# Windowed attention with queries and keys projected token-major, in steps of 128 tokens

**Profile.** How to read it: one execution, slowest core, us unless ns; L and a number is a source line. 1 busy time by engine, 2 the same in 40 slices (tenths; PEclk the granted TensorE clock), 3 DMA queues, 4 the chain that set the end, 5 groups by cost and what they waited for, 6 DMA issues and landing times.

```text
span 1003.2 us, 30517 instructions; the slowest of 8 cores (996.2 to 1003.2 us)
## 1 busy us (share of the span) xinstructions
PE 907.1 (90%) x11044; PEld 715.2 (71%) x11104; DVE 826.4 (82%) x2053; ACT 852.3 (85%) x1936; POOL 489.4 (49%) x463
## 2 busy tenths in 40 slices
PE   4899999999999999999867679999999999999995
PEld 3677877777777777777644457778777777777784
DVE  4899999999999999999714398798987987988982
ACT  3699999999999999999832369899999899999994
POOL 7456555546455546555500154455554544554530
PEclk9999999999999999999957799999999999999997
DMA  8220220130022022033200022032040220220000
GB/s 254 60 55 2 71 59 2 29 77 27 8 73 52 8 70 56 2 75 76 86 1 1 0 54 55 2 76 55 11 106 16 75 56 1 76 56 27 14 7 8
DMA packets 67411, 46.10 MB, mean 46 GB/s; under 512 B 52032, under 2 KB 55872, under 8 KB 67136
## 3 DMA queue, kind: packets, MB, share of 16 engines
q1 hardware_dynamic: 67264, 44.15, 17.6%
HBM read 37.67 MB, written 0.18 MB: 38 GB/s over the span
## 4 chain that ended last, share of the span: by engine, by line
PE 35%; ACT 30%; issue 16%; DVE 15%; POOL 2%; DMA 0%; ACTq 0%; DVEq 0%; POOLq 0%; SPq 0%
PE psum L567 6%; PE psum L428 5%; ACT band L847 4%; ACT band L832 4%; PE psum L594 3%; ACT khat L863 3%; PE psum L607 3%; PE psum L438 3%; ACT squares L868 2%; ACT L929 2%; DVE q_terms L1136 2%; PE psum L492 2%; PE psum L678 2%; ACT probs L886 2%; ACT heads_out L811 2%
## 5 line engine op out<-in xcount | busy, mean ns | idle before, releaser
L1375 POOL TENSOR_TENSOR probs<-probs,inv_sum 128x512 f32<-128x512 f32 (+1 forms) x96 | 90.0, 938 | 273.9 <-DVE inv_sum L1095 273.9
L567 PE MATMUL psum<-khat,q_rotated 128*32 128x256 f32 x2608 | 165.5, 381 | 5.3 <-ACT khat L863 3.7
L1383 POOL TENSOR_TENSOR k_rotated<-k_terms 128x512 f32<-128x512 f32 (+2 forms) x96 | 107.1, 1116 | 129.3 <-DVE k_terms L1136 129.3
L489 PE MATMUL psum<-xs,wqk_split 128*128 128x256 f32 (+2 forms) x384 | 120.4, 313 | 12.0 <-ACT xs L792 4.9
L1136 DVE SCALAR_TENSOR_TENSOR k_terms<-psum,vecs,rotary 128x512 f32<-128x512 f32 (+2 forms) x192 | 118.3, 657 | 8.0 <-ACT squares L868 6.9
L567 PEld LDWEIGHTS psum<-khat,q_rotated 128*32 128x32 f32 x2608 | 89.9, 109 | 45.7 <-issue 12.3
L1390 POOL TENSOR_TENSOR q_rotated<-q_terms 128x512 f32<-128x512 f32 (+2 forms) x96 | 107.3, 1118 | 25.8 <-DVE q_terms L1136 25.1
L1136 DVE SCALAR_TENSOR_TENSOR q_terms<-psum,vecs,rotary 128x512 f32<-128x512 f32 (+2 forms) x192 | 117.2, 651 | 0.4 <-ACT squares L868 0.3
L832 ACT ACTIVATE band<-probs_t 32x256 f32<-32x256 f32 (+1 forms) x288 | 109.4, 380 | 7.7 <-DVE probs_t L1104 3.1
L492 PE MATMUL psum<-xs,wqk_split 128*128 128x256 f32 (+2 forms) x384 | 111.5, 290 | 4.1 <-DVE xs L1056 3.9
L863 ACT ACTIVATE khat<-k_normed 32x512 f32<-32x512 f32 (+2 forms) x192 | 107.9, 562 | 6.2 <-DVE k_normed L1162 2.8
(11 more groups left out here) (136 smaller groups left out, 2035.2 us busy)
## 6 DMA issues: line engine op xcount, KB each, us to landing
wqk<-w_qk_dram SPq DMA_DIRECT2D x48, 256.0 KB, 4.6
wv<-w_v_dram SPq DMA_DIRECT2D x12, 512.0 KB, 6.6
wo<-w_o_dram SPq DMA_DIRECT2D x12, 512.0 KB, 7.5
khat<-khat SPq DMA_DIRECT2D x48, 128.0 KB, 3.3
w<-w_dram SPq DMA_DIRECT2D x12, 341.0 KB, 4.9
w<-w_dram SPq DMA_DIRECT2D x12, 192.0 KB, 5.0
rotary<-rot_dram SPq DMA_DIRECT2D x2, 1024.0 KB, 12.1
rotary<-rot_dram SPq DMA_DIRECT2D x1, 2048.0 KB, 9.1
```

The lines of the kernel that those rows point to most:

```text
L489: mm(out, high, xs[:, 0, 0:TOK[n]], start=True, stop=False)
L567: last = mm(bank[WIN * q:WIN * (q + 1), j * width:(j + 1) * width], qr[:, ab, WIN * i:WIN * (i + 1)], khat[:, gw, ab, :, WIN * i:WIN * (i ...
```

**Starting point.**

| | us |
|---|---|
| kernel before, median of 3 runs (1005.36 to 1118.66) | 1006.34 |
| the profiled execution | 1004.94 |
| its span, slowest core (eight cores: 996.2 to 1003.2) | 1003.2 |
| busy TensorE matmul (x11044) | 907.1 (90%) |
| busy ScalarE (x1936) | 852.3 (85%) |
| busy VectorE (x2053) | 826.4 (82%) |
| busy GpSimd (x463) | 489.4 (49%) |

**Task.**

```python
def attn_layer(x, Wqkv, qs, ksc, Wo):            # 16 heads of 64 features
    q, k, v = split(x @ Wqkv)
    q = l2norm(q) * qs
    k = l2norm(k) * ksc
    q = q * cos * scale + rotate_half(q) * sin * scale
    k = k * cos / scale + rotate_half(k) * sin / scale
    return local_attention(q, k, v) @ Wo         # windows of 32, each sees itself and the one before

def ffn_layer(x, ...):                           # layer norm, W1, exact GELU gate, W2 (inner size 341)
    return a * gelu(gate) @ W2 + b2

def stack(x):                                    # 6 layers, the same weights in both stacks
    for i in range(6):
        x = attn_layer(shift_tokens(x), ...) + x
        x = ffn_layer(shift_tokens(x), ...) + x
    return x

x = x + 0.5 * stack(layernorm(x))
x = x + full_attention(layernorm(x))
x = x + 0.5 * stack(layernorm(x))
```

**Modification.** A step is one tile of 128 tokens: four steps for each pass of the first stack, three (384 tokens) for each pass of the second, 42 steps in all. A step has two units of eight heads, 84 units in all. Queries and keys are projected with the tokens on the partitions (one matmul of 512 columns where there were two of 256). The squares are then summed with a reduction on VectorE; the rotary factors, multiplied by the layer's scales, come from a small table that GpSimd makes for each step. GpSimd rotates, and multiplies queries and keys by their inverse lengths; TensorE transposes both back, and ScalarE copies them out of PSUM. A score matmul contracts over 128 features (two heads) and writes 128 columns where one over 128 wrote 256, twice. The multiplication of the scores by the queries' inverse lengths is gone. Blocks of the past window are moved by DMA from the SP queue, three or four transfers for each unit, and no longer by ScalarE; VectorE places two of the own blocks and ScalarE two. The transfers that kept the last 32 keys for the next step are gone, as all keys of a pass stay in place. The feed-forward part of a step is issued three steps later. In the diff below lines are left out; the order of work of every engine was rewritten, of which a part of TensorE's is shown.

```diff
     for layer in range(LAYERS):
-        steps += [(layer, 0, CT, 0, 0), (layer, CT, CT, 1, 0)]
+        steps += [(layer, P * t, P, t, 0, layer) for t in range(TILES)]
     for layer in range(LAYERS):
 
-        reach = (WIN + 2) * (LAYERS - 1 - layer) + WIN + 1
-        tokens = max(OWN, FREE + -(-reach // WIN) * WIN)
-        steps += [(layer, S - tokens, tokens - (S - SPLIT), 0, 1), (layer, SPLIT, S - SPLIT, 1, 1)]
+        steps += [(layer, P * t, P, t - 1, 1, LAYERS + layer) for t in range(1, TILES)]
...
+class Unit:
+
+    def __init__(self, w):
+        self.i = w
+        self.n, self.half = divmod(w, HALVES)
+        self.slot = w % 2
+        self.tile = START[self.n] // P
+        self.has_past = CHUNK[self.n] > 0
+        self.at = slice(0, P)
+        self.keys_at = P * self.tile
+        self.pairs = slice(PH * self.half, PH * (self.half + 1))
...
+            def place_past(w):
+
+                u = Unit(w)
+                sp.wait_ge(transposed, u.i + 1)
+                need(sp, valued, u.i - 1)
+                if u.i == 0:
+                    sp.wait_ge(cleared, CLEARED)
+                for q in range(1, WPT):
+                    sp.dma_start(band[WIN * (q - 1):WIN * q, u.slot, :, WIN * q:WIN * (q + 1)],
+                                 probs_t[WIN * q:WIN * (q + 1), u.slot, :, 0, :]).then_inc(past_moved[u.slot], 16)
+                if u.has_past:
+                    sp.dma_start(band_past[P - WIN:P, u.slot, :, :], probs_t[0:WIN, u.slot, :, 0, :])\
+                        .then_inc(past_moved[u.slot], 16)
...
+            def project(w):
+
+                u = Unit(w)
+                n = u.n
                 pe.wait_ge(xs_ready, n + 1)
-                pe.wait_ge(w_low, splits_until(n // 2, g))
-                for half in range(2):
-                    high, low = (wqk_split[:, g, i, P * (at + half):P * (at + half + 1)] for i in range(2))
-                    out = bank[:, half, 0:TOK[n]]
-                    mm(out, high, xs[:, 0, 0:TOK[n]], start=True, stop=False)
-                    mm(out, low, xs[:, 0, 0:TOK[n]], start=False, stop=False)
-                    pe.wait_ge(xs_low, n + 1)
-                    last = mm(out, high, xs[:, 1, 0:TOK[n]], start=False, stop=True)
-                last.then_inc(done, 1)
-
-            def keys(w):
...
-            def project(w, bank, at, done):
-
-                n, g = divmod(w, GROUPS)
+            def make_static():
+
+                for half_of_tiles, bank in enumerate((2, 3)):
+                    for t in range(2):
+                        for cs in range(2):
+                            for qk in range(2):
+                                for half in range(2):
+                                    kind = 4 * qk + (2 - half if cs else 0)
+                                    at = ((t * 2 + cs) * 2 + qk) * DH + HALF * half
+                                    tile = 2 * half_of_tiles + t
...
-            def lengths(w):
-
-                pe.wait_ge(squared, 2 * w + 2)
-
-                need(pe, clamped, w)
-                need(pe, k_norm, w)
-                tl = TL[w // GROUPS]
-                for qk in range(2):
-                    last = sum_to_rows(pL[:, qk * CTL * WIN:(qk * CTL + tl) * WIN], head_sel[:],
-                                       [squares[:, qk, half, :] for half in range(2)], tl)
-                last.then_inc(summed, 1)
-
-            def spread_keys(w):
-
-                pe.wait_ge(rooted, w + 1)
-                need(pe, k_norm, w)
-                spread(inv_rows[:, 1, :], p_ksp, lambda q: with_window(w // GROUPS, q)).then_inc(spread_k, 1)
+                mm(psum[:, 0, :], x[:, 1, :], qh, start=False, stop=True)
...
+            def turn_keys(w):
+
+                u = Unit(w)
+                pe.wait_ge(k_unit, u.i + 1)
+                need(pe, queries_set, u.i)
+                for p in range(PH):
+                    last = nc.tensor.transpose(p_turned[:, P * p:P * (p + 1)],
+                                               turned_in[u.slot][:, QK + P * p:QK + P * (p + 1)], identity[:])
+                last.then_inc(k_turned, 1)
+
+            def turn_queries(w):
+
+                u = Unit(w)
+                pe.wait_ge(q_unit, u.i + 1)
+                pe.wait_ge(keys_set, u.i + 1)
+                for p in range(PH):
+                    last = nc.tensor.transpose(p_turned[:, P * p:P * (p + 1)], turned_in[u.slot][:, P * p:P * (p + 1)],
+                                               identity[:])
+                last.then_inc(q_turned, 1)
...
             def scores(w):
 
-                m, gw = divmod(w, GROUPS)
-                qr = q_rotated[:, w % 2, :, :]
-                width = GH * 2 * WIN
-                bank = pS[w % 2]
-                pe.wait_ge(q_rot, w + 1)
-                pe.wait_ge(keys_set, w + 1)
-                pe.wait_ge(keys_set_too, w + 1)
-                for j in range(TL[m]):
-                    for ab in range(2):
-                        for q in range(min(WPT, WINS[m] - WPT * j)):
-                            i = WPT * j + q
-                            last = mm(bank[WIN * q:WIN * (q + 1), j * width:(j + 1) * width],
-                                      qr[:, ab, WIN * i:WIN * (i + 1)],
-                                      khat[:, gw, ab, :, WIN * i:WIN * (i + 2)],
-                                      start=False, stop=(ab == 1), skip_group_check=True)
+                u = Unit(w)
+                pe.wait_ge(queries_set, u.i + 1)
+                pe.wait_ge(keys_set, u.i + 1)
+                for p in range(PH):
+                    for q in range(WPT):
+                        at = u.keys_at + WIN * q
+                        last = mm(pS[WIN * q:WIN * (q + 1), 4 * WIN * p:4 * WIN * (p + 1)],
+                                  q_t[:, u.slot, p, WIN * q:WIN * (q + 1)],
+                                  khat[:, PH * u.half + p, :, at:at + 2 * WIN],
+                                  start=False, stop=True, skip_group_check=True)
                 last.then_inc(scored, 1)
...
-            def place_past(w):
-
-                m = w // GROUPS
-                act.wait_ge(transposed, w + 1)
-                need(act, valued, w)
-                if has_past(m):
-                    q = WIN * past_block(m)
-                    run(band_past[q:q + WIN, PAST_BLOCKS.index(past_block(m)), :, :], probs_t[0:WIN, 0, :, 0, :], ACT.Copy)
-                if TL[m] > 1:
-                    run(band[P - WIN:P, 0, :, P:SPAN], probs_t[0:WIN, 1, :, 0, :], ACT.Copy)
-                for q in range(1, min(WPT, WINS[m])):
-                    rows, nj = slice(WIN * q, WIN * (q + 1)), with_window(m, q)
-                    last = run(band[WIN * (q - 1):WIN * q, 0:nj, :, WIN * q:WIN * (q + 1)],
-                               probs_t[rows, 0:nj, :, 0, :], ACT.Copy)
-                last.then_inc(placed, 1)
-
-            def place_keys(w):
...
+            def set_queries(w):
+
+                u = Unit(w)
+                act.wait_ge(q_turned, u.i + 1)
+                need(act, scored, u.i - 1)
+                run(q_t[:, u.slot, :, :].rearrange("p a t -> p (a t)"), p_turned, ACT.Copy).then_inc(queries_set, 1)
...
+                need(act, scored, u.i - 3)
+                for hh in range(2):
+                    rows = slice(DH * hh, DH * (hh + 1))
+                    last = run(khat[rows, u.pairs, hh, WIN + u.keys_at:WIN + u.keys_at + P],
+                               p_turned[rows, :].rearrange("p (a t) -> p a t", t=P), ACT.Copy)
...
+            def products(w):
+
+                u = Unit(w)
+                dve.wait_ge(squared, u.i + 1)
+                dve.wait_ge(tabled, u.n + 1)
+                need(dve, k_rotated, u.i)
+                need(dve, q_rotated, u.i)
+                for c, terms in enumerate((cos_terms, sin_terms)):
+                    factors = table[:, u.n % 2, c, :].rearrange("p (a f) -> p a f", a=2).unsqueeze(2)
+                    last = v.tensor_tensor(terms.rearrange("p (a h f) -> p a h f", a=2, f=DH),
+                                           qk_banks.rearrange("p (a h f) -> p a h f", a=2, f=DH),
+                                           factors.to_broadcast([P, 2, HH, DH]), ALU.mult)
+                last.then_inc(qk_prod, 1)
+
+            def sum_squares(w):
+
+                i = Unit(w).i
+                dve.wait_ge(squared, i + 1)
+                need(dve, logged, i)
+                v.reduce_sum(norm2[:], squares.rearrange("p (r f) -> p r f", f=DH), AX_X).then_inc(summed, 1)
+                dve.wait_ge(summed, i + 1)
+                v.tensor_scalar(norm2[:], norm2[:], NORM_EPS ** 2, None, ALU.max).then_inc(clamped, 1)
...
-            def normalise_keys(w):
-
-                t = TOK[w // GROUPS]
-                dve.wait_ge(spread_k, w + 1)
-                dve.wait_ge(k_rot, w + 1)
-
-                need(dve, keys_set, w)
-                need(dve, keys_set_too, w)
-                v.tensor_tensor(k_normed[:, :, 0:t], k_rotated[:, :, 0:t],
```

(85 more changed lines are left out.)

897 lines of the change are left out of this document (367 added, 530 removed).

**Predicted.** The prediction took the fullest engine's work per unit as the bound, with TensorE, ScalarE and VectorE almost full. Minus 70 us plus 25 of bubbles in the second stack, no change elsewhere, gave 960 us, range 905 to 1,025.

**After the run.** Change in run time: +1.4%.

The changed kernel takes 1019.75 us (median of 4 runs, 1017.89 to 1028.82) where the kernel before took 1005.85 us on the same chip: a ratio of 1.014, 95% interval 1.011 to 1.0171. The highest time of each kernel, 1118.66 and 1028.82 us, comes from a slower state that some executions of either kernel fall into, and the ratio leaves these out. The change made the kernel slower by some 14 us, where 960 us, a gain of 45, had been forecast; the time lies inside the range of the prediction.

The account below looks back on a forecast made before the run.

Parts of the forecast that it names:

- VectorE was to come out even: VectorE, per unit: loses the key scaling and key copies, gains a reduction over 1,024 elements; about even.
- nothing outside the units was to change: Outside the two stacks' units: no change elsewhere, so nothing added to the sum of minus 70 plus 25 us.
- It took the time as the fullest engine's work per unit, times the units: Whole kernel: time is work per unit on the fullest engine times units, 84 instead of 96.
- TensorE was to stay as it is per unit: TensorE: about 80 of 165.5 us of scores go, spreads and sums too; eight transposes, 2.8 us a unit, come in; unchanged.
- ScalarE was to gain 0.5 us a unit: ScalarE: past blocks go to DMA, one own block to VectorE; 36 more table loads cost 46 us; perhaps 0.5 us/unit gained.
- The first stack was to keep some 9.8 us a unit: First stack: its 48 units stay the same size and keep about 9.8 us each.
- The second stack was to gain 45 us: Second stack: 36 units of 10 us, 360 against some 430, less bubbles of one to two us at each of 18 steps.
- The strongest way to the other side was the transfers that place past blocks: Past-block transfers queue and stretch the loop: 2 us more on each of 84 units, about 1,040 us; slower by over 2%: 0.18.

**Why the time rose.**

The main cause: the change took work off TensorE, which paced the kernel before, and off ScalarE, and put it on VectorE and GpSimd, so that VectorE became the pacing engine, busy 78.0 of 81.9 us of a pass (one layer of the first stack) where TensorE had been busy 77.3 of 79.5. Its busy time per unit grew from 9.19 to 9.75 us, and of the new figure 0.7 us is time in which small VectorE instructions with all their operands in SBUF stand behind a running GpSimd instruction. With the worst of them, the bound on the squared lengths, replaced by a reduction of the same width, which takes 170 ns each time instead of 525 in the mean, the kernel took 1001.95 us instead of 1019.75. The second cause lies outside the units: turning the rotary tables token-major on TensorE, in 64 small products, stands on the chain of waits for 13.8 and 9.1 us ahead of the two stacks; with the tables read from memory in their final order it took 1000.83 us. Each is worth more than the 13.9 us by which the change is slower, and with both the kernel took 981.73 us, 0.978 of the time before.

The forecast was a gain of 45 us, and the profiled executions show a loss of 14.4. The 59 us between them are 18.6 in the first stack, 25.1 ahead of the two stacks, and 15.7 by which the second stack gained less than forecast. Two steps failed: VectorE was to come out even, and nothing outside the units was to change. The steps one by one:

- **It took the time as the fullest engine's work per unit, times the units.** That held in the main, with another engine as the fullest: cutting GpSimd's work by 61 us, with VectorE's kept, gained nothing, and cutting VectorE's busy time by 25 to 30 us gained 18 to 20. It left out the fixed order of work: VectorE also stands for ScalarE, so that 107 us less work on ScalarE, which was a quarter idle, gained 13.6, and 34 us of placements moved to it from VectorE cost 32.
- **TensorE was to stay as it is per unit.** It fell from 9.66 to 8.80 us (77.27 / 8, 70.40 / 8). The eight transposes of a unit were mis-sized: 2.8 us a unit by the records of the full attention, two to a product with identity; the transposes used here are one record each, 56.2 and 54.3 us in all, 1.3 us a unit. Halving the score columns took 72 us off, near the 80 forecast.
- **ScalarE was to gain 0.5 us a unit.** It gained 0.75 (75.9 to 69.9 us per pass), table loads included: 42 pairs, each load 1283 ns. The mechanism was right.
- **VectorE was to come out about even.** This step failed, and with it the main cause was missed. It weighed the operations (scaling and copying keys out, a reduction in) and not their form. The kernel before held the guesses of the inverse lengths in PSUM; the changed one holds lengths and guesses in SBUF, beside a GpSimd that is busy 59% of the span instead of 49%. Without the 0.7 us of waits VectorE's unit would be near 9.05 us, about even indeed (the kernel before had 0.1 us of such waits in its 9.19).
- **The first stack was to keep some 9.8 us a unit.** A unit took 9.96 us before and 10.24 after (passes of 79.7 and 81.9 us, 8 units each); the stretch from first exponential to last output grew by 18.6 us where no change was forecast.
- **The second stack was to gain 45 us (430 down to 360 plus 25 of bubbles).** From its first exponential to its last output it went from 415.4 to 386.1 us, a gain of 29.3. The 385 came out partly by luck: a unit took 10.4 us (62.2 / 6) and not 10, and all the rest of the stretch took 13 us and not 25. By this measure the 430 they were set against was 15 us too high, which is nearly the whole of the shortfall.
- **Nothing else was to change.** This step failed too: 25.1 us came ahead of the two stacks. The table building stood in the diff as 64 matmuls and was put at nothing; with it gone the kernel took 18.9 us less.
- **The strongest way to the other side was the transfers that place past blocks.** It did not happen: they land in 2.0 us, and TensorE idles only 4.4 us in all ahead of the products that use them, at the ends of the stacks. The period did grow, but by VectorE.

Open remains how the last 20 us, from the 981.73 us with both costs gone down to the forecast 960, divide: the second stack's start and end, the 0.4 us of waits for GpSimd that stay in each unit, and VectorE's stops for ScalarE were seen and not each measured alone.

**What to carry to other kernels.**

When work leaves the fullest engine, the next one sets the time: add up the new work per engine and unit, and for VectorE add what its instructions wait for GpSimd, which depends on where the operands lie. Here a reduction in place of a tensor_scalar on 16 elements took 170 ns each time, and an instruction with one input in PSUM 290 to 293 ns each time, GpSimd busy or not. Price set-up work that the change adds ahead of a pipeline as you price the loop. Moving work to an engine that is a quarter idle can cost more than it saves, when that engine's fixed order puts it ahead of what the full engine waits for, and when it makes other instructions meet GpSimd: 0.4 us a unit moved from VectorE to ScalarE cost 32 us.

**What the hardware showed that was not expected.**

- A VectorE instruction on 128x16 took between 174 and 1273 ns, by what GpSimd was doing at its start, and when it met GpSimd busy it ended some 30 ns after GpSimd's instruction. One on 128x128 ended some 147 ns after it.
- As the order of work repeats, such a meeting is the same in each step: the layer norm's 128x128 instruction took 708 ns in the median and 291 where GpSimd was idle. Removing work moves the meetings to other instructions: with 34 us of placements taken off VectorE, a 128x16 instruction that had always taken 174 to 178 ns took 423 in the mean.
- An fp32 transpose of 128x128 on TensorE is one record of 291 ns in the mean, 167 ns of busy time each behind one another. The Trainium skill, page "TensorE: Matmul & The Clock Gate", section "Part 4: PE-mode transpose", has about 275 ns for a bf16 one among other work; the trace's 291 for fp32 is close.
